# A mask added to the attention scores in eight 64-row matmuls on 64x64 array tiles instead of sixteen 32-row ones

**Profiler page.** The page is one execution under the profiler, slowest core; times in us unless marked ns, Lnnn a source line. Parts: engine busy times, 40 slices in busy tenths (PEclk is TensorE's granted clock), DMA queues, the critical chain, the costliest instruction groups (busy, mean ns, idle before and its releaser), DMA issues.

```text
span 317.2 us, 11937 instructions
## 1 busy us (share of the span) xinstructions
PE 275.9 (87%) x4969; PEld 235.4 (74%) x4969; DVE 222.2 (70%) x497; ACT 153.5 (48%) x301; POOL 149.4 (47%) x311
## 2 busy tenths in 40 slices
PE   3799989999999898967879998999999999999700
PEld 2577777778787677856658887888889999999700
DVE  4869978999999878895556769965447676667200
ACT  3268756777777776863742362212224445443100
POOL 6445444454555444792661101101037778555664
PEclk9999999999999999997999999999999999999965
DMA  6831333333333320020331101110102332332322
GB/s 197 247 93 37 104 103 103 95 110 102 106 103 105 99 75 4 4 71 2 85 90 39 36 0 33 35 33 0 35 1 84 85 85 41 28 33 25 27 26 25
DMA packets 26822, 20.66 MB, mean 65 GB/s; under 512 B 2496, under 2 KB 23744, under 8 KB 26768
## 3 DMA queue, kind: packets, MB, share of 16 engines
q1 hardware_dynamic: 23072, 17.14, 18.5%
q0 software_dynamic: 3696, 2.76, 6.6%
HBM read 14.25 MB, written 5.64 MB: 63 GB/s over the span
## 4 chain that ended last, share of the span: by engine, by line
PE 61%; DVE 12%; DMA 10%; issue 9%; POOL 4%; ACT 3%; POOLq 1%; SPq 0%; DVEq 0%; ACTq 0%
PE turned_probs L589 10%; PE turned_probs L718 8%; PE bank L604 7%; DMA out_rows<-ye,to_row 6%; PE scores L581 5%; PE scores L699 4%; PE scores L701 4%; PE scores L700 4%; PE bank L676 4%; PE scores L575 4%; POOL out_rows L538 4%; PE bank L559 4%; PE bank L620 2%; DMA normed<-t_sb 2%; PE bank L555 2%
## 5 line engine op out<-in xcount | busy, mean ns | idle before, releaser
L873 ACT ACTIVATE silu<-scores 128x512 f32<-128x512 f32 (+1 forms) x60 | 32.3, 540 | 85.3 <-PE scores L701 81.3
L1178 DVE TENSOR_TENSOR gated<-silu,scores 128x512 f32<-128x512 f32 (+1 forms) x60 | 36.9, 616 | 35.1 <-ACT silu L873 32.2
L462 POOL TENSOR_TENSOR k_masked<-qk,slot_mask 128x512 f32<-128x512 f32 x32 | 33.3, 1041 | 53.0 <-issue 37.3
L699 PE MATMUL scores<-unit_parts,w_high 128*128 128x512 f32 (+1 forms) x120 | 48.7, 406 | 2.1 <-DVE gated L1178 1.2
L793 ACT ACTIVATE probs_t<-turned_probs 128x1024 f32<-128x1024 f32 x32 | 32.8, 1024 | 35.0 <-PE turned_probs L589 34.9
L961 DVE TENSOR_REDUCE row_max<-scores 128x16 f32<-128x1024 f32 x32 | 39.2, 1224 | 13.8 <-PE scores L581 13.4
L718 PEld LDWEIGHTS turned_probs<-w_sb,gated 128*128 128x128 f32 x352 | 45.4, 191 | 3.6 <-DVE gated L1178 1.5
L718 PE MATMUL turned_probs<-w_sb,gated 128*128 128x128 f32 x352 | 46.6, 275 | 0.4 <-DVE gated L1178 0.4
L701 PE MATMUL scores<-unit_parts,w_low 128*128 128x512 f32 (+1 forms) x120 | 43.6, 363 | 0.0
L700 PE MATMUL scores<-unit_parts,w_high 128*128 128x512 f32 (+1 forms) x120 | 43.5, 362 | 0.0
L538 POOL DMA_INDIRECT out_rows<-ye,to_row x21 | 32.7, 1557 | 16.8 <-DMA out_rows<-ye,to_row 12.2
(11 more groups left out here) (180 smaller groups left out, 479.1 us busy)
## 6 DMA issues: line engine op xcount, KB each, us to landing
w_sb<-in_w SPq DMA_DIRECT2D x21, 256.0 KB, 2.8
xc_t<-in_turned SPq DMA_DIRECT2D x32, 128.0 KB, 2.1
normed<-t_sb SPq DMA_DIRECT2D x8, 256.0 KB, 2.8
out_rows<-x_sb SPq DMA_DIRECT2D x8, 256.0 KB, 2.3
x_sb<-in_x SPq DMA_DIRECT2D x2, 256.0 KB, 3.8
x_sb<-in_x SPq DMA_DIRECT2D x1, 512.0 KB, 5.4
shared_room<-normed,from_row POOLq DMA_INDIRECT x21, 2.7
out_rows<-ye,to_row POOLq DMA_INDIRECT x21, 3.3
```

The lines of the kernel that those rows point to most:

```text
L462: pool.tensor_tensor(k_masked[:, par, :, :], qk[:, par, 1, :].unsqueeze(1).to_broadcast([P, J, P]), slot_mask[:, :].unsqueeze(2).to_broadc ...
L699: pe.matmul(into, w_high[:, m % 2, k, columns], high, start=True, stop=False)
L1178: dve.tensor_tensor(gated[:, n % 2, f, 0:width], silu[:, f % 2, 0:width], bank[2 * (f % 2) + 1][:, 0:width], ALU.mult).then_inc(gated_read ...
```

**Old kernel.**

| what | value |
|---|---|
| time, median of 3 runs | 320.66 us (319.22 to 322.18) |
| the profiled execution's own time | 319.04 us |
| its span | 317.2 us |
| mean granted TensorE clock | 0.973 |
| TensorE matmuls | 275.9 us busy (87%), 4969 instructions |
| TensorE weight loads | 235.4 us busy (74%), 4969 instructions |
| VectorE | 222.2 us busy (70%) |
| ScalarE | 153.5 us busy (48%) |
| GpSimd | 149.4 us busy (47%) |

**Reference program.**

```python
logits = jnp.einsum('bhqd,bhkd->bhqk', q, k) * SCALE
masked = jnp.where(mask, logits, -1000000000.0)   # mask is 64 x 64, the same for all b and h
weights = jax.nn.softmax(masked, axis=-1)
```

**Modification.** The selection matrix and the mask bias no longer hold the 64 rows of the mask as two chunks of 32 rows, copied to each group of 32 partitions. They hold all 64 rows once in the lower and once in the upper 64 partitions. One matmul contracts over 64 rows, so the second accumulating round is gone, and banks g = 0, 2 use the lower and g = 1, 3 the upper row half of the array.

```diff
-        row_select = sb("row_select", [P, 2, S], BF16)
-        mask_rows = sb("mask_rows", [P, 3, S], U8)
-        mask_bias = sb("mask_bias", [P, 2, S], BF16)
+        row_select = sb("row_select", [P, S], BF16)
+        mask_rows = sb("mask_rows", [P, S], U8)
+        mask_bias = sb("mask_bias", [P, S], BF16)
...
-            for g in range(G):
-                rows = slice(g * 32, (g + 1) * 32)
-                pool.affine_select(out=row_select[rows, :, :], in_=row_select[rows, :, :], compare_op=ALU.not_equal,
-                                   fill=1.0, base=0, pattern=[[-32, 2], [1, S]], channel_multiplier=-1)\
+            for half in range(2):
+                rows = slice(half * S, (half + 1) * S)
+                pool.affine_select(out=row_select[rows, :], in_=row_select[rows, :], compare_op=ALU.not_equal,
+                                   fill=1.0, base=0, pattern=[[1, S]], channel_multiplier=-1)\
                     .then_inc(rows_selected, 1)
...
-                for c in range(2):
-                    for b in range(2):
-                        for g in range(G):
-                            rows = slice(g * 32, (g + 1) * 32)
-                            pe.matmul(bank[g][b * S:(b + 1) * S, 0:J * S], row_select[rows, c, :],
-                                      mask_bias[rows, c, :].unsqueeze(1).to_broadcast([32, J, S]),
-                                      start=(c == 0), stop=False, tile_position=(g * 32, b * S))
+                for b in range(2):
+                    for g in range(G):
+                        rows = slice(g % 2 * S, (g % 2 + 1) * S)
+                        pe.matmul(bank[g][b * S:(b + 1) * S, 0:J * S], row_select[rows, :],
+                                  mask_bias[rows, :].unsqueeze(1).to_broadcast([S, J, S]),
+                                  start=True, stop=False, tile_position=(g % 2 * S, b * S))
...
-            dve.tensor_scalar(mask_bias[:, :, :], mask_rows[:, 0:2, :], -1.0, 1e9 / SCALE, ALU.add, ALU.mult)\
+            dve.tensor_scalar(mask_bias[:, :], mask_rows[:, :], -1.0, 1e9 / SCALE, ALU.add, ALU.mult)\
```

More of the change, by code:

```diff
@@ L326, in _ @@
             sp.dma_start(xc_t[:, 0, :, :], turned[:, 0, :, :]).then_inc(turned_loaded[0], 16)
-            sp.dma_start(mask_rows[:, :, :], mask).then_inc(mask_loaded, 16)
+            sp.dma_start(mask_rows[:, :], mask).then_inc(mask_loaded, 16)
             sp.dma_start(x_sb[:, 0:GROUP, :], x_tiles[:, 0:GROUP, :]).then_inc(x_loaded[0], 16)
@@ L389, in _ @@
             pool.wait_ge(pool_step, 4)
-            for g in range(G):
-                rows = slice(g * 32, (g + 1) * 32)
-                pool.affine_select(out=row_select[rows, :, :], in_=row_select[rows, :, :], compare_op=ALU.not_equal,
-                                   fill=1.0, base=0, pattern=[[-32, 2], [1, S]], channel_multiplier=-1)\
+            for half in range(2):
+                rows = slice(half * S, (half + 1) * S)
+                pool.affine_select(out=row_select[rows, :], in_=row_select[rows, :], compare_op=ALU.not_equal,
+                                   fill=1.0, base=0, pattern=[[1, S]], channel_multiplier=-1)\
                     .then_inc(rows_selected, 1)
-            pool.wait_ge(rows_selected, G)
+            pool.wait_ge(rows_selected, 2)
             for half in range(2):
@@ L567, in score @@
                     pe.wait_ge(mask_ready, 2)
-                    pe.wait_ge(rows_selected, G)
+                    pe.wait_ge(rows_selected, 2)
                 at_least(pe, k_spread, n + 1)
                 at_least(pe, shift_ready, n)
-                for c in range(2):
-                    for b in range(2):
-                        for g in range(G):
-                            rows = slice(g * 32, (g + 1) * 32)
-                            pe.matmul(bank[g][b * S:(b + 1) * S, 0:J * S], row_select[rows, c, :],
-                                      mask_bias[rows, c, :].unsqueeze(1).to_broadcast([32, J, S]),
-                                      start=(c == 0), stop=False, tile_position=(g * 32, b * S))
+                for b in range(2):
[4 more added lines that the diff above has]
+                                  start=True, stop=False, tile_position=(g % 2 * S, b * S))
                 for b in range(2):
@@ L944, in _ @@
             dve.wait_ge(mask_loaded, 16)
-            dve.tensor_scalar(mask_bias[:, :, :], mask_rows[:, 0:2, :], -1.0, 1e9 / SCALE, ALU.add, ALU.mult)\
+            dve.tensor_scalar(mask_bias[:, :], mask_rows[:, :], -1.0, 1e9 / SCALE, ALU.add, ALU.mult)\
                .then_inc(mask_ready, 1)
-            dve.tensor_reduce(row_any[:, :], mask_rows[:, 2, :], X, ALU.max).then_inc(mask_ready, 1)
+            dve.tensor_reduce(row_any[:, :], mask_rows[:, :], X, ALU.max).then_inc(mask_ready, 1)
             dve.wait_ge(mask_ready, 3)
@@ L1292 @@
     w_by_in = np.stack([np.asarray(w).T for w in (L0_xattn_Wq, L0_xattn_Wk, wv, L0_xattn_Wo)], axis=1)
-    mask = np.asarray(mask_SxS2_bk0)
-    by_row = np.stack([np.tile(mask[0:32], (4, 1)), np.tile(mask[32:64], (4, 1)), np.tile(mask, (2, 1))], axis=1)
+    by_row = np.tile(np.asarray(mask_SxS2_bk0), (2, 1))
     given = [x, turned, by_row, w_by_in, L0_ffn_ln_g, L0_ffn_ln_b,
```

**Outcome.** The kernel needs nearly the same time, 0.48% less.

The changed kernel takes 318.0 us (median of 20 runs, 316.17 to 322.37), the kernel before 319.99 us in its 20 runs beside it. The ratio is 0.9952, with a 95% interval of 0.9929 to 0.9975: 0.5% faster. The profiled execution of the changed kernel took 318.10 us, with a span of 316.3 us. A run more than 1.5% above the fastest of its kernel counts as slow, and no ratio here includes one, so a ratio can differ a little from that of the medians.

A forecast was written before the change was run, and what follows sets the result against it. The prediction took TensorE to bound the attention. Of possible gains of up to 3.5 us in the mask and 0.5 us in issue gaps it took about a third, 1.2 us, giving 319.5 us, range 316.3 to 323.0.

The forecast's parts named there:

- That TensorE bounds the attention: Attention: TensorE busy 19.45 of 20 us, only short issue gaps, so mask cost lies on the path in each of 32 tiles.
- That the mask would give back part of 0.11 us a tile: Mask matmuls on TensorE: fewer instructions to issue return up to 0.11 us per tile, 3.5 us in all.
- The strongest way to the other side: Mask matmuls: their order makes three staggered rounds, not two; 0.12 us more per tile, 3.8 us, 324.5 us; slower by over 1%: 0.17.
- That the gaps of issue would shrink by 7%, 0.5 us in all: TensorE issue gaps: 16 fewer of some 240 instructions per tile shorten 0.24 us by 7%, 0.5 us in all.

**Why the prediction was right on the time and wrong on the way.**

The prediction was 319.5 us, no change beyond 1%, and the changed kernel takes 318.0 us against 319.99 before (ratio 0.9952, 0.9929 to 0.9975). The time lies in the range. The steps behind it did not hold. A loss of 5.0 us, where it counted a gain of 1.2, and a gain of 6.2 us, of which it counted 0.5 at most, nearly cancelled; that the time came out in the range owes much to luck.

The attention is a pipeline of equal steps on TensorE, one for each tile. In 28 of them, from 26.20 to 140.06 us before and from 27.48 to 140.16 us after, a step that nothing delays (a clean step) grew from 3.64 to 3.82 us, 5.0 us in all, because the mask matmuls now have another tile shape than the scores behind them. What lay above the clean steps fell from 11.9 to 5.7 us, by 6.2 us; most of it is idle time of TensorE between two instructions without a wait for a semaphore, which the profile's chain of waits calls issue. The difference is a gain of 1.2 us, and the smaller pauses are its main cause.

**That TensorE bounds the attention held.** In every version most of the chain of waits runs through it, at a granted clock of 1.00 from 24 to 138 us.

**That the mask would give back part of 0.11 us a tile failed.** The prediction took 1.2 us from the step between 0.35 us (the mask in the chain) and 0.24 us (first mask matmul to first score matmul). Instead the mask kept its 0.35 us, the first score matmul came 0.35 us after the first of the mask instead of 0.24, and the scores behind grew from 0.43 to 0.62 us in the chain. The cause is the change of tile shape that the diff brings in. Before, mask and scores both ran on 32x64 tiles, and the scores started while mask matmuls were running. Now 64x64 tiles are followed by 32x64 ones. With one 64-row matmul of two columns put between the old mask and the scores, the clean step grew to 3.94 us and the time to 324.31 us (ratio 1.0168); the same matmul with 32 rows left a cleanest step of 3.70 us (ratio 1.0072). The Trainium skill, "TensorEngine Tiling (Array Packing)", section "Key Properties", says that changing the tiling mode drains TensorE, while tiles of one mode run side by side. The trace agrees, with 0.31 us for the two changes that the extra matmul makes. The prediction counted array rounds and instructions and never asked whether the neighbours had the same shape.

**The strongest way to the other side, named as three staggered rounds from the order of the matmuls (3.8 us, to 324.5 us), was the wrong mechanism for a loss of the right sort.** With the eight matmuls reordered to fill four tiles at once, mask and scores took 0.96 us of the chain against 0.97, and the kernel took 317.79 us. With the old sixteen put on four tiles at a time they took 0.80 us against 0.78. The array did lose 5.0 us, but to the shape.

**That the gaps of issue would shrink by 7%, 0.5 us in all, was mis-sized.** The time called issue in the chain from 24 to 138 us fell from 7.3 to 3.1 us, by more than half. The prediction applied the share of removed instructions to the pauses, as if each instruction had its part in them. The pauses follow the 16.4 KB packets in which the instructions arrive: before the change those of 0.08 us or more between 27.5 and 136 us end 2.2 to 2.9 us after such a packet starts. How much of a pause shows depends on how many instructions a clean step asks for and on how long the array works on them. The kernels that were run, ordered by instructions per us of a clean step:

| kernel | instructions a step | clean step, us | per us | issue, 24 to 138 us | above 28 clean steps, us |
|---|---|---|---|---|---|
| before | 238 | 3.64 | 65 | 7.3 | 11.9 |
| before, sixteen mask matmuls reordered | 238 | 3.67 | 65 | 6.8 | 12.2 |
| before, half of the mask left out | 222 | 3.53 | 63 | 8.9 | 12.6 |
| changed, eight tiny matmuls more | 238 | 3.88 | 61 | 4.8 | 8.3 |
| before, one 64-row matmul more | 240 | 3.94 | 61 | 3.3 | 5.4 |
| changed, eight mask matmuls reordered | 222 | 3.81 | 58 | 3.3 | 6.0 |
| changed | 222 | 3.82 | 58 | 3.1 | 5.7 |

With half of the mask left out the number of instructions was that of the changed kernel, yet the pauses stayed those of the kernel before, and it took 316.14 us, not the 309.5 us expected of it with the small pauses of the changed kernel. With the extra 64-row matmul the number was as high as before, the step the longest, and the pauses were those of the changed kernel. So fewer instructions alone do not make the pauses small, and a longer step does so without them: the longer array work of the changed kernel hid pauses that the shorter one had shown.

**What stays open.** No run moved the end of a block of instructions, so that the pauses are waits for the next block rests on their place behind the packets and not on an experiment. Why some packets come 5.5 to 6.7 us behind the one before, and so bring the pauses near 1 us and above, was not tried. What the removed instructions alone gave of the 6.2 us was not separated from what the longer work gave. Whether a change of shape empties the whole array, or only the rows that a tile of the other shape takes in, the runs do not tell apart. Each row of the table is one execution, so a microsecond more or less in it is not to be read. And the gain of 2.0 us between the medians is larger than the 1.2 us of the 28 steps: the profiled executions (319.04 and 318.10 us) differ by 0.9 us, as the changed one entered the 28 steps 1.3 us later, at a granted clock of 0.86 from 0 to 24 us against 1.00, and was 1.0 us shorter behind them, at 1.00 from 138 to 150 us against 0.86.

**What to carry to other kernels.**

On TensorE, compare the tile shape of a matmul group with its neighbours' before counting rows and rounds: here one change of shape cost 0.18 us a step, more than half of the sixteen matmuls that it replaced, and a single two-column matmul of another shape, with a change before and one behind it, cost 0.30 us. In a long unrolled stream of small matmuls, look in the chain for "issue" pauses at equal distances in instructions. Where they are there, array time that is taken away can come back in part as pauses (6.8 of 8.1 us here, between the changed kernel and the one with half of the mask and as many instructions), and array time that is added can cost less than it seems.

**What the runs showed of the hardware that I had not expected.**

- The cost of a change of shape lies on both sides of the seam: the first matmul of the new shape starts 0.11 us later, and the sixteen fp32 score matmuls behind it take 0.62 instead of 0.43 us of the chain, though only the shape ahead of them differs. Why the second part arises was not tried.
- Sixteen 32-row matmuls put on eight tiles or on four tiles at a time differ by 0.02 us (0.78 against 0.80 us for mask and scores): the order within one shape hardly mattered here.
- The kernel before spent 7.3 of 114 us in pauses of issue, with a DMA share of only 0.27 in that stretch. Three in a row were 244 matmuls and weight loads apart, and the long ones, here and in the other kernels, came when a packet of instructions started 5.5 to 6.7 us behind the last one instead of about 4.
